# Four stages of a decoder in one memory map, each stage's first block prepared in the stage before, and a causal mask moved from VectorE to GpSimd

**Profiler page.** The page is one execution under the profiler, slowest core; times in us unless marked ns, Lnnn a source line. Parts: engine busy times, 40 slices in busy tenths (PEclk is TensorE's granted clock), DMA queues, the critical chain, the costliest instruction groups (busy, mean ns, idle before and its releaser), DMA issues. The chain is left out here.

```text
span 2210.9 us, 29440 instructions
## 1 busy us (share of the span) xinstructions
PE 2059.4 (93%) x11179; PEld 1644.1 (74%) x11200; DVE 1073.2 (49%) x1815; ACT 849.0 (38%) x1706; POOL 428.3 (19%) x359
## 2 busy tenths in 40 slices
PE   8999999999999998799996899999959999899997
PEld 6888888888888887678875678888747777655664
DVE  2333333333333333677666533322255778989763
ACT  4333433343343333422221432222234554687443
POOL 3000300030012000212101122222212432344432
PEclk9999999999999999899998999999979999899999
DMA  4002000200110001210101422101031002260001
GB/s 190 19 19 95 19 21 29 102 19 19 44 70 19 19 19 45 89 39 1 38 19 58 145 94 86 53 24 67 10 147 50 23 18 82 110 214 35 20 20 38
DMA packets 25920, 123.12 MB, mean 56 GB/s; under 512 B 3632, under 2 KB 3696, under 8 KB 14576
## 3 DMA queue, kind: packets, MB, share of 16 engines
q1 hardware_dynamic: 23408, 113.59, 14.1%
q10 hardware_dynamic: 2432, 8.46, 1.2%
HBM read 107.29 MB, written 14.75 MB: 55 GB/s over the span
## 5 line engine op out<-in xcount | busy, mean ns | idle before, releaser
L59 PE MATMUL a_ring<-a_xT_h,a_w_h 128*128 128x512 f32 x512 | 208.5, 407 | 4.7 <-POOL a_w_l L155 3.0
L247 DVE COPY a_kT<-a_ring 128x512 f32<-128x512 f32 x64 | 44.3, 692 | 331.2 <-PE a_ring L61 315.1
L61 PE MATMUL a_ring<-a_xT_h,a_w_l 128*128 128x512 f32 x512 | 200.3, 391 | 0.0
L60 PE MATMUL a_ring<-a_xT_l,a_w_h 128*128 128x512 f32 x512 | 199.9, 390 | 0.0
L155 POOL TENSOR_TENSOR a_w_l<-a_w_raw,a_w_h 128x512 fp32r<-128x512 f32 x64 | 81.0, 1309 | 594.0 <-ACT a_w_h L161 593.9
L1088 DVE TENSOR_TENSOR c_act_m<-c_act_f,c_mask_rows 128x512 f32<-128x512 f32 x64 | 44.3, 692 | 223.2 <-ACT c_act_f L977 217.9
L920 POOL TENSOR_TENSOR c_act_l<-c_act_m,c_act_h 128x512 fp32r<-128x512 f32 x64 | 82.7, 1293 | 293.1 <-ACT c_act_h L979 293.1
L190 ACT ACTIVATE a_probs<-a_ps_s,a_negmax 128x128 f32<-128x128 f32 x256 | 90.7, 366 | 94.5 <-DVE a_negmax L254 94.5
L205 ACT ACTIVATE a_v<-a_ring 128x512 f32<-128x512 f32 x64 | 38.0, 598 | 219.1 <-PE a_ring L61 216.7
L1520 POOL TENSOR_TENSOR d_oT_l<-d_inv_o,d_oT_h 128x512 fp32r<-128x512 f32 x64 | 88.7, 1386 | 155.3 <-ACT d_oT_h L1666 155.1
L59 PEld LDWEIGHTS a_ring<-a_xT_h,a_w_h 128*128 128x128 f32 x512 | 96.4, 188 | 23.5 <-POOL a_w_l L155 6.8
(11 more groups left out here) (368 smaller groups left out, 5209.5 us busy)
## 6 DMA issues: line engine op xcount, KB each, us to landing
a_xT_raw<-in_xT_dram SPq DMA_DIRECT2D x16, 1024.0 KB, 4.9
a_w_raw<-in_w_attn_dram SPq DMA_DIRECT2D x12, 1024.0 KB, 9.9
f_raw<-in_w_ternary_dram SPq DMA_DIRECT2D x12, 1024.0 KB, 4.9
c_res<-in_w_ffn_dram SPq DMA_DIRECT2D x32, 256.0 KB, 3.2
c_mask_rows<-c_mask_dram ACTq DMA_DIRECT2D x16, 512.0 KB, 3.6
a_w_raw<-in_w_attn_dram SPq DMA_DIRECT2D x16, 256.0 KB, 6.1
acc<-in_x_dram SPq DMA_DIRECT2D x1, 4096.0 KB, 20.8
b_c_raw<-in_ctxT_dram SPq DMA_DIRECT2D x4, 1024.0 KB, 6.1
```

The source lines that it names most:

```text
L59: nc.tensor.matmul(out, st_h, mv_h, start=first, stop=False)
L60: nc.tensor.matmul(out, st_h, mv_l, start=False, stop=False)
L61: return nc.tensor.matmul(out, st_l, mv_h, start=False, stop=last)
L247: dve.tensor_copy(kT[:, j % 2], ring[2 * (j % 2) + 1][:]).then_inc(k_ready, 1)
```

**Starting point.**

| what | before |
|---|---|
| time, median of 3 runs | 2217.53 us |
| the profiled execution's own time | 2212.66 us |
| its span | 2210.9 us |
| TensorE matmul busy (PE) | 2059.4 us, 93% |
| VectorE busy (DVE) | 1073.2 us, 49% |
| ScalarE busy (ACT) | 849.0 us, 38% |
| GpSimd busy (POOL) | 428.3 us, 19% |

**Reference program.**

```python
def attn(x, w_qkv, w_out):                       # stage A: 16 heads of 128
    q, k, v = split_heads(x @ w_qkv.T)
    weights = softmax(einsum('bqhd,bkhd->bhqk', q, k) * scale)
    return einsum('bhqk,bkhd->bqhd', weights, v).reshape(B, S, H * D) @ w_out.T

def xattn(query, kv, Wq, Wg, bg, Wkv, Wo):       # stage B: linear attention over the context, gated
    q, k = feature_map(query @ Wq.T), feature_map(kv @ Wk.T)
    out = (q @ einsum('bhsd,bhse->bhde', k, v)) / (q @ k_sum + EPS) * sigmoid(query @ Wg.T + bg)
    return out @ Wo.T

def ffn(x, Wr, br, W1, W2):                      # stage C: 4 of 16 blocks of 128 chosen per token
    mask = one_hot_top4(softmax(x @ Wr.T + br))
    return (gelu(x @ W1.T) * mask) @ W2.T

def powered(x, Wq, Wk, Wv, Wo, gamma, beta):     # stage D: 16 heads of 32
    q, k = layer_norm(q * gamma + beta), layer_norm(k * gamma + beta)
    attn = einsum('bqhd,bkhd->bhqk', q, k) ** 2
    attn = where(tril, attn, 0.0)                # the causal mask of the change
    return (attn @ v) / (sum(attn) + EPS) @ Wo.T

x = layernorm(x + attn(x)); x = layernorm(x + xattn(x, ctx)); x = layernorm(x + ffn(x))
x = layernorm(x + powered(x)); x = layernorm(x + wkv(x, ctx)); x = layernorm(x + ternary_ffn(x))
```

**Patch.** All four stages are laid out at fixed offsets of one memory map with one PSUM tensor and one identity matrix. Each stage becomes a set of five engine functions plus a dictionary `ahead` of pieces that the stage before calls in its last token block. Stages B, C and D share one block without a barrier between them; stage A has a block of its own before it. Stage C's token loop is written out instead of a loop on the engines. Semaphores of a finished stage are cleared inside a later one. In stage D the mask is a selection by GpSimd on both halves of the squares, in place of VectorE's multiplication.

```diff
 def decoder(...):
-    with nc.sbuf_tensor("acc", [P, TG * TB, D], F32) as acc:
-        used = self_attention(nc, x_dram, xT_dram, w_attn_dram, acc, held[0])
-        used = linear_cross_attention(nc, ctxT_dram, w_cross_dram, bg_dram, acc, x1_dram, held[1], used)
-        held[0].close()
-    used = blockwise_ffn(nc, w_ffn_dram, wr_dram, br_dram, x1_dram, x2_dram, held[2], used)
-    held[1].close()
-    powered_wkv_ternary(...)
+    base = -(-nc.sbuf_base // 128) * 128
+    with ExitStack() as ctx:
+        ctx.enter_context(nc.sbuf_tensor("space", [P, (base - nc.sbuf_base + SPACE) // 4 + 1], F32))
+        banks = ctx.enter_context(nc.psum_tensor("banks", [P, 8, D], F32))
...
+        with nc.Block() as block:
+            @block.sync
+            def _(sp):
+                attention.sync(sp, cross)
...
+        rest = [(cross, attention.semaphores.used, ffn), (ffn, cross.semaphores.used, powered), (powered, ffn.semaphores.used, None)]
+        with nc.Block() as block:
+            @block.tensor
+            def _(pe):
+                for stage, old, following in rest:
+                    stage.tensor(pe, old, following)
...
 # stage A, end of the load queue; ScalarE and VectorE in the last two token blocks
+        sp.wait_ge(w_split, GROUPS * 4 * KT)
+        cross.ahead["loads"](sp)
+        sp.wait_ge(xT_split, GROUPS * TG * KT)
+        cross.ahead["value_weights_load"](sp)
...
+                if left == 1 and j == 1:
+                    cross.ahead["context_highs"](act)
+                if left == 1 and j >= 2:
+                    cross.ahead["key_highs"](act, (2 * j - 4, 2 * j - 3))
...
+            if left == 0:
+                cross.ahead["norm_in"](dve)
 # stage B, last token block
+                if not more:
+                    if i == 0:
+                        ffn.ahead["turns"](pe, (0, 1))
+                    if i == 2:
+                        ffn.ahead["logits"](pe)
+                    if i == 3:
+                        ffn.ahead["logits_back"](pe)
...
+            if m == 0 and not more:
+                ffn.ahead["bank_free"](pe)
...
+            else:
+                ffn.ahead["weight_lows"](gps, range(4))
 # stage C: the last norm of B in its first block, D's start in its last
+                if first and i == 0:
+                    cross.ahead["last_statistics"](dve)
+                if first and i == 1:
+                    cross.ahead["last_rows"](dve)
...
+                if not more:
+                    powered.ahead["vector"](dve, i)
 # stage D, the mask
-            def masks(t, m):
-                for half in range(2):
-                    dve.wait_ge(S["square_ready"], (t * KT + m) * 2 + half + 1)
-                    each = weights[:, 2 * half:2 * half + 2].rearrange("p j (b q) -> p (j b) q", b=TB)
-                    dve.tensor_tensor(each, each, causal[:].unsqueeze(1).broadcast_to([P, 2 * TB, P]), ALU.mult).then_inc(S["masked"], 1)
+        def masks(t, m):
+            for half in range(2):
+                gps.wait_ge(S["square_ready"], (t * KT + m) * 2 + half + 1)
+                each = weights[:, 2 * half:2 * half + 2].rearrange("p j (b q) -> p (j b) q", b=TB)
+                gps.affine_select(out=each, in_=each, compare_op=ALU.is_ge, fill=0.0, base=0,
+                                  pattern=[[0, 2 * TB], [1, P]], channel_multiplier=-1).then_inc(S["masked"], 1)
...
             for m in range(KT):
+                masks(t, m)
                 scale_values(t, m)
```

More of the change, by code:

```diff
@@ L17 @@
+import math
 from contextlib import ExitStack
+from dataclasses import dataclass, field
 import concourse.bass as bass
@@ L33, with __init__, free, __call__ @@
 TOK = TB * P
[L36 to L48, removed]
+UNIT = 8192
+UNITS = 25
+SPACE = UNITS * UNIT + 8000
+ACC_AT, STAGING_AT = (0, 4 * UNIT), 4 * UNIT
+B_KEYS_AT = (8 * UNIT, 10 * UNIT)
+B_SMALL_AT = (UNITS * UNIT, UNITS * UNIT + 1088)
+D_EARLY_AT, C_KEPT_AT = UNITS * UNIT + 4576, UNITS * UNIT + 5216
+IDENT_AT = (SPACE - 512, SPACE)
+class Memory:
+    def __init__(self, nc, base):
+        self.nc, self.base, self.taken = nc, base, []
+    def free(self, at, size):
+        return at + size <= SPACE and all(at + size <= lo or hi <= at for lo, hi in self.taken)
+    def __call__(self, name, shape, dt=F32, at=None, start=0):
+        size = -(-math.prod(shape[1:]) * (2 if dt == BF16 else 4) // 32) * 32
+        if at is None:
+            at = min(place for place in [start] + [hi for lo, hi in self.taken if hi >= start] if self.free(place, size))
+        assert self.free(at, size), name
+        self.taken.append((at, at + size))
+        return self.over(name, shape, dt, at)
+    def over(self, name, shape, dt, at):
+        return self.nc.alloc_sbuf_tensor_at(name, shape, dt, offset=self.base + at)
+class Semaphores:
+    def __init__(self, nc):
+        self.nc, self.held, self.used = nc, ExitStack(), []
+    def __call__(self, name):
+        self.used.append(self.held.enter_context(self.nc.semaphore(name)))
+        return self.used[-1]
+@dataclass
+class Stage:
+    sync: object
+    gpsimd: object
+    scalar: object
+    vector: object
+    tensor: object
+    semaphores: object
+    ahead: dict = field(default_factory=dict)
 def clear_all(gps, semaphores):
@@ L69, in make_identity @@
                       pattern=[[-1, P]], channel_multiplier=1).then_inc(ready, 1)
[L74 to L118, removed]
-            for kt in range(KT):
[L121 to L163, removed]
-                for kt in range(KT):
[L165 to L212, removed]
-                        q_evac(j)
-                        probsT_evac(j - 1)
-                        o_evac(j - 1)
-                        exps(j)
@@ L381 @@
+    return Stage(sync, gpsimd, scalar, vector, tensor, sem)
 class LayerNorm:
@@ new lines, in xT_transposes @@
+    def xT_transposes(pe, t, kt):
+        if kt == 0:
+            if t:
+                pe.wait_ge(xs_loaded, t * 16)
+                pe.wait_ge(maskT_ready, t)
+            else:
+                pe.wait_ge(cross.ahead["x1_ready"], TB)
+                pe.wait_ge(cross.ahead["xT_split"], TG * KT)
+        elif t or kt >= 2:
+            pe.wait_ge(xT_split, t * KT + (kt if t else kt - 1))
+        for i in range(TB):
+            last = nc.tensor.transpose(xT_bank(t, kt)[:, i * P:(i + 1) * P], xs[:, i, kt * P:(kt + 1) * P], ident[:])
+        last.then_inc(xT_done, 1)
@@ new lines, in logits, with logits_back @@
+    def logits(pe, t):
+        pe.wait_ge(xT_split, t * KT + KT)
+        if t == 0:
+            pe.wait_ge(wr_split, 1)
+        for kt in range(KT):
+            last = split3(nc, small(t)[0:NB, :], wr_h[:, kt], wr_l[:, kt], xT_h[t % 2][:, kt], xT_l[t % 2][:, kt], kt == 0, kt == KT - 1)
+        last.then_inc(logits_done, 1)
+    def logits_back(pe, t):
+        pe.wait_ge(logits_ready, t + 1)
+        pe.sem_inc(pe_waited, 1)
+        for b in range(TB):
+            last = nc.tensor.transpose(small(t)[:, b * NB:(b + 1) * NB], logitT[t > 0][:, b * P:(b + 1) * P], ident[0:NB, 0:NB])
+        last.then_inc(back_done, 1)
@@ new lines, in mask_transposes, with bank_free, sync, store @@
+    def mask_transposes(pe, t):
+        pe.wait_ge(chain, t * CHAIN + CHAIN)
+        if t == 0:
+            pe.wait_ge(identb_ready, 1)
+        for b in range(TB):
+            last = nc.tensor.transpose(smallb(t)[0:NB, b * P:(b + 1) * P], mask[:, b], identb[:])
+        last.then_inc(maskT_done, 1)
+    def bank_free(pe):
+        pe.wait_ge(maskT_ready, 1)
+    def sync(sp, old, powered):
+        for n in range(FIRST_PIECES, NC * 4):
+            if n == 16:
+                cross.ahead["last_store"](sp)
+            if n == 24:
+                sp.wait_ge(cross.ahead["stored"], TG * 16)
+            piece(sp, n)
+        def store(t):
+            sp.wait_ge(x2_ready, t * TB + TB)
+            sp.dma_start(x2_dram[t], res[:]).then_inc(x2_stored, 16)
+        def body(t, first, more):
+            if more and not first:
+                sp.wait_ge(xT_done, t * KT + KT)
+                sp.dma_start(xs[:], x1_dram[t + 1]).then_inc(xs_loaded, 16)
+            if not first:
+                store(t - 1)
+                sp.wait_ge(x2_stored, t * 16)
+            if first:
+                await_split(sp, NC * 4)
+            sp.dma_start(res[:], x1_dram[t]).then_inc(res_loaded, 16)
+        groups(body)
+        sp.wait_ge(cleared, 1)
+        powered.ahead["loads"](sp)
+        store(TG - 1)
+        sp.wait_ge(x2_stored, TG * 16)
@@ new lines, in gpsimd, with body @@
+    def gpsimd(gps, old, powered):
+        def body(t, first, more):
+            for i in range(NB):
+                gps.wait_ge(act_high, t * NB + i + 1)
+                gps.tensor_tensor(act_l[:, i % 2], act_m[:, i % 2], act_h[:, i % 2].bitcast(F32), ALU.subtract).then_inc(act_split, 1)
+                if first and i == 0:
+                    cross.ahead["last_power"](gps)
+                if not first and i == 0:
```

(291 more changed lines are left out.)

3494 lines of the change are left out of this document (1714 added, 1780 removed), and 10 rows, old and new, of the table slots.

**Estimate beforehand.** The prediction took the kernel to be bound by TensorE, matmuls covering 93% of the span. Boundaries 67, clock 6 and mask 3 us sum to 76 off 2217.5, so 2142 us, 8 times in 10 between 2118 and 2168.

**After the run.** The kernel now needs 2.4% less time.

The changed kernel takes 2163.61 us (median of 4 runs, 2161.8 to 2167.21) beside 2216.99 us for the kernel before on the same chip: a ratio of 0.9761, 95% interval 0.9744 to 0.9778, 53.4 us less. The forecast was 2142 us. The profiled execution took 2165.2 us with a span of 2163.3 us, against 2210.9 us before.

The account below looks back on a forecast made before the run.

Parts of the forecast that it names:

- 67 us of TensorE's idle time at the three boundaries: Stage boundaries: moving loads, splits and transposes into the stage before removes 67 of 81.7 us of TensorE's idle time.
- for drained buffers: Second and third stage boundaries: about 3 and 4 us of TensorE's idle time stay; the first keeps 8 us.
- the mask's 3 us: Fourth stage: the causal mask leaves VectorE (46 us of multiplications), stays hidden on GpSimd, and VectorE's relief gains 3 us.
- perhaps 6 us: Boundary windows, granted clock 0.52 to 0.87: without idle time most matmuls there run at full clock, worth perhaps 6 us.
- the estimate of 1.0 to 1.7 us: Fourth stage's mask: time of one GpSimd selection of 1024 elements, estimated from 294 ns for 128 and a 960 ns fill.
- The strongest way to the other side: Fourth stage: GpSimd's selection and scaling serial before every weighted sum, 107 us, ending near 2252 us; chance of slower 0.03.

**Why the time fell by 53 us and not by 76.**

**What made the kernel faster.** The kernel is faster by 53 us because TensorE no longer stands idle between the stages, and the larger part of that comes from the next stage's preparation being done while TensorE still works on the last block of the stage before. The prediction said this and was right in it: loads, splits and transposes of the next stage are done early, and 67 us of TensorE's idle time at the three boundaries go. In windows around the boundaries (860 to 960, 1160 to 1240 and 1560 to 1640 us) TensorE idled 25.3, 30.9 and 24.7 us before and 10.1, 5.5 and 4.3 us after the change: 61 us less, close to the 67. From the last product of one stage to the first of the next it took 18.6, 29.7 and 26.2 us before and 2.1, 0.7 and 0.7 us after.

Two runs split the cause. With a barrier put back between the last three stages and everything else left, the kernel took 2181.8 us, beside 2162.8 for the changed kernel and 2219.7 for the kernel before. So 19 us hang on the missing barrier, 11.5 us of that on the last layer norm and store of the third stage, and 38 us remain without it. The second run moved the fourth stage's preparation from the shadow of the third stage to its own start, with no barrier and the first tokens loaded early: 37 us were lost at that one boundary, and from the third stage's last product to the fourth's first scores it took 56.6 us, against 52.0 in the kernel before and 18.5 after the change. That run's order of the programs put all weight splits ahead of the first values, which cost a wait of 10.8 us, so some 26 us are left for the preparation itself, an estimate. That is still more at one boundary than the missing barrier gave at two. The first two boundaries were not taken apart in this way, and no run has the memory map or the written-out token loop of the third stage alone; the loop had little to give, since TensorE idled only 1.9 us from 1260 to 1600 us before the change.

**The step that failed.** The prediction let the second and third boundary keep only 3 and 4 us "for drained buffers", and so took it that a piece of work moved ahead finds its data there. At the third boundary it did not. The transposes of the fourth stage's tokens were put behind the second hidden product of the third stage's last block, but their load stood in a queue that first had to store the previous block's output and see it land. TensorE stood 17.3 us in the middle of a stage in which it had waited less than 1 us from 1240 us on before the change. It is the wait of the kernel before (17.1 us), moved from behind the third stage into it, with the same chain in front of it. Before, VectorE's norm let the store out 7.0 us after TensorE's last product, the load went out 4.3 us later and the tokens were there after another 5.8 us; after the change these were 5.9, 4.3 and 7.0 us. With that one load issued ahead of the store the kernel took 2142.7 us, 20.1 us less; 17 us are the wait and 3 us the products that ran at 630 ns in place of 390 after it. That is nearly all of the 21.6 us between 2142 and 2163.6 us.

That the kernel with the early load lies within 1 us of the forecast of 2142 us is in part luck, since the terms do not match one by one. Between its profiled execution and that of the kernel before, TensorE's idle time fell by 56.6 us where 67 were forecast and its busy time by 13.0 us where 6 were, the mask's 3 us are absent, and stage A lost some 4 us that nobody had forecast.

**The clock.** The prediction gave "perhaps 6 us" for products that no longer run at a lowered clock. TensorE's busy time fell by 6.8 us (9.5 us in a second trace of the changed kernel), and by 13.0 us with the tokens loaded early. The granted clock, averaged over the span, rose from 0.97 to 0.98 and 0.99. The direction fits and the size was set too low once the 17 us wait is gone. No run isolates this term, and the trace before lacks 21 matmul records.

**The mask.** The prediction had it hidden on GpSimd and 3 us gained from VectorE's relief. Hidden is right: a selection took 1.10 us at the median, inside the estimate of 1.0 to 1.7 us, and the way from the first scores to the ternary MLP took 289.8 us in both kernels (292.2 us in a second trace of the changed kernel, so the equality is no finer than 2 or 3 us). The 3 us are not there: with the mask put back on VectorE the kernel took 2161.98 us beside 2162.84, where it should have risen to about 2166. VectorE lost 47 us of multiplications but was only 33 us less busy, since its other instructions took longer beside GpSimd's selections, and TensorE's waits mostly changed places: 5.2 us less for the low part of the tokens, 4.1 us more for the division, 2.7 us new for GpSimd. Why the mask brings nothing is read from these waits and not tested further.

**The strongest way to the other side**, selection and scaling serial in front of each weighted sum, did not come: TensorE waited 2.7 us in three waits for GpSimd, not 107 us. The projections between scores and weighted sums cover it: in the first head group the scores begin at 1603.2 us, GpSimd is done at 1609.5 us, and the weighted sums begin at 1611.7 us.

**Left open.** In every trace of the changed kernel and its variants stage A's first output product came 3.4 to 5.5 us later than in the kernel before (53.8 us). In the changed kernel's trace the last piece of the first tokens was used at 11.35 us in place of 9.53, its issue having taken 0.74 us in place of 0.43, and the next weights followed later too. GpSimd also fills constants there first. But the fills end at 2.7 us and the first low part starts at 6.8, so they do not delay it. Why the transfers are later was not tried.

**What to carry to other kernels.**

Work moved ahead of a stage's end must bring its load with it, and what counts is not the place of the load in the program but what stands in front of it in its queue: here one store that waits for a norm cost 20 us. Preparation in the shadow of the stage before was worth more here than the absence of a barrier; without the preparation at the last boundary, a kernel with no barrier had the whole gap again (56.6 us against 52.0). After a reordering look for the largest single waits of the kernel before by their tile, not by their place: one of nearly unchanged length somewhere else can mean, as here (17.1 and 17.3 us), that its cause has not been touched. And an engine's relief brought nothing where the waits for it merely took turns. A forecast that comes out within 1 us once one wait is taken away is still to be checked term by term.

**What the runs showed of the hardware.**

- GpSimd and VectorE stretch each other. While VectorE did the masks, GpSimd's scaling of 128x512 values took 1902 ns at the median and its copy 1606 ns; with the masks gone from VectorE, 1050 and 840 ns (610 ns for the copy in a second trace). VectorE's multiplication took 1160 ns at best and 2070 at worst, GpSimd's selection 1092 and 2018. The Trainium skill, SBUF — State Buffer, section "SBUF: two separate sides", says that VectorE with two SBUF inputs and a GpSimd operation that reads SBUF take turns on a shared pair of ports, each holding it for a whole instruction. The traces agree: the multiplication has two SBUF inputs, its worst case is 910 ns above its best beside a scaling of 1050 ns, and GpSimd's copy is 1010 ns longer at the worst than at its best (611 and 1621 ns) beside a multiplication of 1160 ns.
- GpSimd's selection took 294 ns for 128 elements of each partition and 1104 ns at the median for 1024, which gives an estimate of 0.90 ns for each further element ((1104 - 294) / 896). That is below the 1213 ns median of VectorE's multiplication on the same tile.
- A wait of 17 us lowered TensorE's granted clock, read in windows of 10 us, to 0.50, the level of 1.2 GHz; it was 0.81 in the window after the work had come (1498.0 us), and 1.00 in the next (columns as in the windows above):

```profile
1470.00:1480.00 10.00, 10.00 (x46) 8.29 (x45) 4.66 (x8) 2.40 (x4) 2.59 (x2) 1.00 0.27 105
1480.00:1490.00 10.00, 0.77 (x4) 0.31 (x2) 5.59 (x13) 1.23 (x2) 2.62 (x2) 0.67 0.25 105
1490.00:1500.00 10.00, 1.95 (x7) 1.76 (x8) 0.17 (x1) 0.60 (x1) 0.00 (x0) 0.50 0.60 213
1500.00:1510.00 10.00, 10.00 (x38) 8.05 (x37) 1.22 (x2) 1.23 (x2) 1.02 (x1) 0.81 0.01 2
1510.00:1520.00 10.00, 10.00 (x48) 8.28 (x47) 2.41 (x6) 2.69 (x5) 1.56 (x2) 1.00 0.56 210
```
